# Order of the queries around the context product, with M one step earlier

## The diff under test

TensorE now makes KC columns 0 and 1, KC column 2, queries 0, KC column 3, queries 1. ScalarE takes the high half of KC ahead of the high half of queries 0 and the exponential of queries 1, VectorE its low half ahead of the subtraction of queries 1. In the steps of the loop VectorE takes the sum of a pair ahead of the next pair's subtraction instead of behind it. The steps of M (`out_weights`, `m_rows`, high and low half) stand one step of the loop earlier, and the low halves of the value matrix and of M stand behind `q_total` or `q_subtract` of their step. `values` stands ahead of `y_pair` in its step. The PSUM banks of the queries and the two waits that hang on them follow the new order.

```diff
--- before.py
+++ after.py
@@ -27,7 +27,7 @@
 
 
 K_BANKS = [(2, 3), (0, 1)]
-Q_BANKS = [(0, 1), (0, 1), (0, 1), (2, 3), (0, 1), (2, 3), (0, 1), (2, 3)]
+Q_BANKS = [(0, 1), (0, 1), (2, 3), (0, 1), (2, 3), (0, 1), (2, 3), (0, 1)]
 KC_BANK = 2
 H_BANK = 4
 GATE_BANK = 6
@@ -544,11 +544,11 @@
                         split_weight(i)
                 if a:
                     q_exponent(a, 0)
-                    q_exponent(a, 1)
-                    q_high(a, 0)
                     act.wait_ge(kc_ready, a.at(1, 1))
                     nc.scalar.activation(kc[:, HI, :, :], ps[:, KC_BANK:KC_BANK + 2, :], ACT.Copy,
                                          scale=1.0 / (S_K * S_C)).then_inc(kc_hi, 1)
+                    q_high(a, 0)
+                    q_exponent(a, 1)
                 if f:
                     for t in range(CC):
                         act.wait_ge(ht_ready, f.at(2, t + 1))
@@ -559,7 +559,7 @@
                     if s == 3:
                         act.wait_ge(bd_f, a.at(1, 1))
                         nc.scalar.activation(bd[:, HI, :], bdf, ACT.Copy).then_inc(bd_hi, 1)
-                    if s == 7:
+                    if s == 6:
                         act.wait_ge(m_read, a.at(4, 4))
                         nc.scalar.activation(mm[:, HI, :, :], mf, ACT.Copy).then_inc(m_hi, 1)
                     q_exponent(a, s)
@@ -805,10 +805,10 @@
                 if a:
                     q_subtract(a, 0)
                     q_total(a, 0)
-                    q_subtract(a, 1)
                     dve.wait_ge(kc_hi, a.at(1, 1))
                     low(kc[:, LO, :, :], ps[:, KC_BANK:KC_BANK + 2, :], 1.0 / (S_K * S_C),
                         kc[:, HI, :, :]).then_inc(kc_split, 1)
+                    q_subtract(a, 1)
                 if f:
                     for t in range(CC):
                         dve.wait_ge(ht_hi, f.at(2, t + 1))
@@ -823,18 +823,18 @@
                             in0=ps[:, M_BANK, :].rearrange("p (j d) -> p j d", j=HC), scalar=1.0 / S_W,
                             in1=pairmask[:, :].unsqueeze(1).to_broadcast([P, HC, P]),
                             op0=ALU.mult, op1=ALU.mult).then_inc(bd_f, 1)
-                    if a and s == 4:
+                    if a and s in (4, 5):
+                        m_rows(a, s - 4)
+                    if a:
+                        q_total(a, s - 1)
+                    if a and s == 3:
                         dve.wait_ge(bd_hi, a.at(1, 1))
                         nc.vector.tensor_tensor(bd[:, LO, :], bdf, bd[:, HI, :], ALU.subtract).then_inc(bd_split, 1)
-                    if a and s in (5, 6):
-                        m_rows(a, s - 5)
-                    if a and s == 7:
+                    if a and s < PAIRS:
+                        q_subtract(a, s)
+                    if a and s == 6:
                         dve.wait_ge(m_hi, a.at(1, 1))
                         nc.vector.tensor_tensor(mm[:, LO, :, :], mf, mm[:, HI, :, :], ALU.subtract).then_inc(m_split, 1)
-                    if a and s < PAIRS:
-                        q_subtract(a, s)
-                    if a:
-                        q_total(a, s - 1)
                     if f and s >= 3:
                         finish_y(f, s - 3)
                 if f and not a:
@@ -950,9 +950,9 @@
                     if not f:
                         pe.wait_ge(w_lo, 4)
                     pe.wait_ge(z1_split, a.at(2, 2))
-                elif s in (1, 2):
-                    pe.wait_ge(q_sub, a.at(8, s))
-                elif s == 3:
+                elif s == 1:
+                    pe.wait_ge(q_sub, a.at(8, 1))
+                elif s == 2:
                     pe.wait_ge(kc_split, a.at(1, 1))
                 else:
                     pe.wait_ge(q_sub, a.at(8, s - 1))
@@ -1000,7 +1000,7 @@
                 if p == 0:
                     pe.wait_ge(m_split, a.at(1, 1))
                 elif p == 1:
-                    pe.wait_ge(q_sub, a.at(8, 7))
+                    pe.wait_ge(q_sub, a.at(8, 8))
                 elif p >= 3:
                     pe.wait_ge(t_done, a.at(8, p - 2))
                 for q in range(2):
@@ -1040,10 +1040,10 @@
                     squares(f)
                 if a:
                     context(a, 0, 2)
+                    context(a, 2, 3)
                     q_pair(a, f, 0)
-                    context(a, 2, 3)
+                    context(a, 3, 4)
                     q_pair(a, f, 1)
-                    context(a, 3, 4)
                 if f:
                     for t in range(CC):
                         pe.wait_ge(hw_done, f.at(2, 2))
@@ -1054,12 +1054,12 @@
                 for s in range(2, PAIRS):
                     if a:
                         q_pair(a, f, s)
+                    if a and s == 2:
+                        values(a)
                     if f:
                         y_pair(f, s - 2)
-                    if a and s == 2:
-                        values(a)
-                    if a and s in (4, 5):
-                        out_weights(a, s - 4)
+                    if a and s in (3, 4):
+                        out_weights(a, s - 3)
                 if not f:
                     weight_sums()
                 for p in range(PAIRS):
```

## The program it belongs to

```python
qh = einsum('bcn,oc->bon', q, Wq).reshape(b, 8, 64, -1)     # q = layernorm(x)
kh = einsum('bcn,oc->bon', k, Wk).reshape(b, 8, 64, -1)     # k = v = ctx
vh = einsum('bcn,oc->bon', v, Wv).reshape(b, 8, 64, -1)
qh = softmax(qh, axis=-2) * 64 ** -0.5                      # over the 64 of a head
kh = softmax(kh, axis=-1)                                   # over the 2048 positions
context = einsum('bhdn,bhen->bhde', kh, vh)
out = einsum('bhde,bhdn->bhen', context, qh)
out = einsum('bcn,oc->bon', out.reshape(b, 512, -1), Wo) + bo
x = x + out / max(norm of out over channels, 1e-12) * g * 16
# second part, on z = layernorm(x), rows of 2048:
gate_probs = softmax(z @ gate_w.T); the top 2 of 8, renormalised
x = x + sum over e of weight[e] * (z @ lora_A[e].T @ lora_B[e].T)
```

## Where the time went without the edit

| what | value |
| --- | --- |
| time, median of 3 | 2398.89 us (2397.79 to 2400.26) |
| the profiled execution | 2402.34 us, span 2400.5 us, granted clock 0.958 |
| TensorE busy | 2194.6 us (91%) |
| VectorE busy | 1690.3 us (70%) |
| ScalarE busy | 1013.0 us (42%) |
| GpSimd busy | 1134.8 us (47%) |
| TensorE waits for the low half of the normalised x (L585, `opnd`) | 82.4 us in 17 waits |
| TensorE waits for the low half of M (L833, `ct_m`) | 44.5 us in 16 waits |

### One profiled run, no edit

How to read it: one execution, slowest core, us unless ns; L and a number is a source line. 1 busy time by engine, 2 the same in 40 slices (tenths; PEclk the granted TensorE clock), 3 DMA queues, 4 the chain that set the end, 5 groups by cost and what they waited for, 6 DMA issues and landing times.

```text
span 2400.5 us, 41412 instructions
## 1 busy us (share of the span) xinstructions
PE 2194.6 (91%) x17264; PEld 1489.0 (62%) x17264; DVE 1690.3 (70%) x2728; ACT 1013.0 (42%) x1393; POOL 1134.8 (47%) x802
## 2 busy tenths in 40 slices
PE   4679999999999999999999989999999999999996
PEld 1455766657566665756666566675756666566664
DVE  5667767677686777768677776777668677776762
ACT  5345353443534444353453524435353443524430
POOL 0074472635537164462626437164562626437163
PEclk8799999999999999999999999999999999999997
DMA  9357374674747467283755738467384755737350
GB/s 290 101 106 167 71 175 95 168 135 106 158 97 176 97 144 172 65 182 89 176 123 117 157 92 180 96 151 158 74 175 92 182 112 132 147 98 169 62 132 36
DMA packets 695691, 315.50 MB, mean 131 GB/s; under 512 B 668880, under 2 KB 669264, under 8 KB 687184
## 3 DMA queue, kind: packets, MB, share of 16 engines
q1 hardware_dynamic: 695504, 312.86, 57.5%
HBM read 111.48 MB, written 33.55 MB: 60 GB/s over the span
## 4 chain that ended last, share of the span: by engine, by line
PE 49%; DVE 26%; DMA 7%; ACT 6%; POOL 6%; issue 4%; SPq 2%; POOLq 0%; DVEq 0%; ACTq 0%
PE ps L867 13%; PE ps L869 13%; PE ps L868 13%; DMA kq<-kx 7%; DVE kx L585 4%; PE ps L915 3%; PE ps L911 3%; DVE ke L724 3%; DVE qmx L720 3%; PE ps L912 3%; DVE opnd L585 3%; DVE qsum L730 3%; POOL kx L360 2%; POOL ke L355 2%; DVE stage L652 1%
## 5 line engine op out<-in xcount | busy, mean ns | idle before, releaser
L355 POOL TENSOR_TENSOR ke<-ke,qrcp 128x1024 f32<-128x1024 f32 x128 | 243.9, 1905 | 604.1 <-DVE qrcp L736 604.1
L867 PE MATMUL ps<-ct_m,kq 128*128 128x256 f16 x1024 | 289.4, 283 | 52.8 <-DVE ct_m L833 44.5
L867 PE MATMUL ps<-kq,ct_m 128*128 128x128 f16 (+1 forms) x1536 | 315.8, 239 | 15.2 <-ACT ke L440 15.2
L868 PE MATMUL ps<-kq,ct_m 128*128 128x128 f16 (+1 forms) x1536 | 315.4, 238 | 0.0
L869 PE MATMUL ps<-kq,ct_m 128*128 128x128 f16 (+1 forms) x1536 | 315.1, 238 | 0.0
L867 PE MATMUL ps<-xh,wb 128*128 128x256 f16 x1024 | 280.9, 274 | 12.4 <-DVE x2t L741 9.4
L461 ACT ACTIVATE ke<-ke 128x1024 f32<-128x1024 f32 x128 | 135.1, 1056 | 372.2 <-DVE ke L724 372.2
L868 PE MATMUL ps<-ct_m,kq 128*128 128x256 f16 x1024 | 289.3, 283 | 0.0
L869 PE MATMUL ps<-ct_m,kq 128*128 128x256 f16 x1024 | 288.7, 282 | 0.0
L360 POOL TENSOR_TENSOR kx<-ke,kx 128x1024 f16<-128x1024 f32 x128 | 279.4, 2183 | 19.5 <-ACT kx L474 19.4
L474 ACT ACTIVATE kx<-ke 128x1024 f16<-128x1024 f32 x128 | 135.2, 1056 | 361.5 <-DMA kq<-kx 244.4
(11 more groups left out here) (153 smaller groups left out, 5361.5 us busy)
## 6 DMA issues: line engine op xcount, KB each, us to landing
stage<-in_x SPq DMA_DIRECT2D x32, 1024.0 KB, 5.9
x2t<-in_xt SPq DMA_DIRECT2D x64, 512.0 KB, 4.7
out<-x2t SPq DMA_DIRECT2D x64, 512.0 KB, 5.2
stage<-in_ctx SPq DMA_DIRECT2D x30, 1024.0 KB, 6.6
wb<-in_aT SPq DMA_DIRECT2D x1, 4096.0 KB, 17.6
x2t<-in_bT SPq DMA_DIRECT2D x2, 2048.0 KB, 15.1
kq<-kx SPq DMA_TRANSPOSE x256, 4.4
stage<-in_ctx SPq DMA_DIRECT2D x3, 512.0 KB, 6.4
```

Of the source, the lines that this page charges most:

```text
L355: nc.gpsimd.tensor_tensor(e, e, r, ALU.mult).then_inc(q_nrm, 1)
L867: nc.tensor.matmul(acc, l_hi, r_hi, start=first, stop=False)
L868: nc.tensor.matmul(acc, l_hi, r_lo, start=False, stop=False)
```

## A guess before measuring

It took TensorE as nearly full, losing time at two places each turn: a ceiling of 10.8 us, 7.6 us after what is given back, times 15 turns 114 us. It predicted 2286 us, range 2255 to 2325 us.

## Timing with the edit

The kernel now needs 5.4% less time.

The changed kernel takes 2269.02 us (median of 4 runs, 2266.87 to 2269.43) against 2398.94 us before: 129.9 us less, a ratio of 0.9456 (95% interval 0.944 to 0.9473). In the profiled execution TensorE was busy 2135.0 of 2267.0 us (94%), with a granted clock of 0.985. Its busy time fell by 59.6 us with the same 17264 matmuls, its idle time by 73.9 us. From gate to gate (L711, the gate's last step) a turn is 135.1 us on average over 14 turns, where it was 143.5 us.

The account below looks back on a forecast made before the run.

Parts of the forecast that it names:

- Two gaps, covered by moved work: TensorE before queries 0 and before the outputs: idle 3.97 and 2.8 us, slow work 2.5 and 1.5 us, ceiling 10.8 us a turn.
- The second slow stretch as a price of the wait for M: TensorE around the outputs: besides the 2.8 us wait, a clock of 0.95 of 30.5 us, some 1.5 us of work.
- The clock's 2.5 us as a gain of its own: Queries 0 on TensorE: 12 matmuls take 5.0 us at clock 0.81, half at full clock, so about 2.5 us a turn.
- M early since no transposition holds its high half: Before the outputs: M, a step earlier and not behind a high half awaiting a transposing DMA, is split before TensorE needs it.
- What is given back: New waits each turn: about 1.7 us for expert activations, 0.5 us for KC's low half, about 1 us for sums.
- 1.7 us for the expert activations: Exponential of queries 1 ahead of the expert activations' high half: VectorE and the first y pair wait about 1.7 us.
- 0.5 us for the low half of KC: At queries 2: they wait about 0.5 us for the low half of KC.
- 1 us for the sums: Sums directly behind their exponentials: VectorE idles up to 0.5 us in two or three steps, about 1 us.
- The strongest way to a slower kernel: Sums await exponentials held behind high halves awaiting transposition: six steps cost 12.6 us against 7.6, about 2470 us; slower: 0.04.

## Review

### Why the prediction was right, and where its steps were off

The main cause of the 129.9 us (2398.9 to 2269.0 us) is that TensorE, nearly full, no longer idles or runs slowly at two places of each turn: before the first pair of queries (queries 0), and before the output product, which needs M, the small matrix made of context and output weights. ScalarE makes the high float16 half of each tensor and VectorE mostly the low one. With the changed front alone (the product of keys and context, KC, ahead of queries 0) it took 2357.7 us, 41.0 us of it; with the changed loop alone (M one step earlier, each sum ahead of the next subtraction) 2322.4 us, 76.3 us of it. With M back in its old steps of the changed kernel, but its low half behind the last subtraction of the queries, it took 2342.3 us, 73.3 us more. That is 15.4 us less than with the front alone; the order of the sums, of the value product and of M's low half differs between these two. With M early, the order of the sums alone is worth 6.0 us (2275.0 us with the old one).

**Two gaps, covered by moved work: right.** The prediction took 3.97 us of idle time and 2.5 us of slow matmuls around queries 0, and 2.8 and 1.5 us around the first output, 10.8 us a turn. After the change neither wait is left, the clock reads 1.00 in both stretches (0.64 and 0.83 before), and TensorE's idle times of one turn, from the context products on, fell from 7.26 us (3.97, 0.21, 2.76, 0.32) to 3.39 us. With about 2.5 + 1.7 us of slow work, this gives 8.1 of the 8.4 us by which the turn got shorter (143.5 to 135.1 us); the prediction had 7.6.

**The second slow stretch as a price of the wait for M: only in part.** With the front alone changed TensorE still waited 2.78 us for M, yet the clock read 1.00 in the 10 us around that wait, where it had read 0.83. Four turns later in the same execution it read 0.83 again (1686 to 1696 us), behind a wait of 2.76 us. So the same wait came with and without a slow stretch; why is not shown. With M late it waited 3.99 us, and then the clock read 0.71 in these 4 us:

```profile
1122.00:1126.00 4.00, 3.65 (x24) 2.86 (x25) 2.90 (x6) 0.00 (x0) 1.49 (x1) 0.71 1.06 253
```

Of the 74.4 us by which the profiled span of that run is longer than the changed kernel's, 38.1 are TensorE's busy time, as its matmuls ran slower, and 36.3 its idle time.

**The clock's 2.5 us as a gain of its own: wrong as a separate term, right in the sum.** In the slow stretch matmuls of 512 columns started every 0.43 us, and after the change every 0.22 us: the levels of 1.2 and 2.4 GHz. The Trainium skill, "TensorE: Matmul & The Clock Gate", section "Wait — 56ns, not 53.3ns?", gives 426.7 and 215.7 ns for them, and the trace agrees. But with 16 idle-filling matmuls in the old order, at full clock, the kernel gained only 8.2 us, since queries 1 waited 1.63 us for VectorE, which was busy with the gate (the expert choice) of the other half, the second part of the batch before. By the rows the 2.5 us count here because the last column of KC also moved ahead of queries 1: counted from the last step of the gate, queries 1 start 0.6 us earlier with 5.3 us more work done. That is 5.9 us of the 6.5 us that gap and slow stretch held. No run moved that column alone.

**M early since no transposition holds its high half: the forecast right, its reason not the one that decides.** Before, M's high half stood behind a high half of queries that a transposing DMA had held:

```profile
1150.23 1.06 ACT L474 ACTIVATE kx<-ke 128x1024 f16<-128x1024 f32 x1 [3.28 <-DMA kq<-kx]
1151.19 1.04 ACT L564 ACTIVATE ct_m<-ct_m 128x1024 f16<-128x1024 f32 x1
```

That hold need not go for M to be in time. With M early under the old order of the sums, ScalarE's waits for the transposing DMA sum to 326.6 us, more than the 244.4 us of before, and TensorE did not wait for M (2275.0 us). Nor is its going enough: with M late under the new order such waits sum to 9.0 us in the whole execution, and TensorE waited 3.99 us for M, as its low half stood behind VectorE's last subtraction and then ran beside GpSimd for 2.89 us. One step earlier is enough for M; whether it was also needed once nothing held the high half is open, since that run put the low half of M behind the subtraction too.

**What is given back: about the right size, from other places.** Predicted were 1.7 us for the expert activations, 0.5 us for the low half of KC and 1 us for the sums. Measured were 1.18 and 0.28 us of TensorE, 0.45 us that queries 1 wait for their bank, and 1.48 us of a y pair (an output pair of the other half). The 1 us for the sums was not seen as such: VectorE idled 0.53 us before three of them, and no wait of TensorE ended on one. The y pair's wait the prediction had not: M's low half takes 2.90 us where it took 1.22 us, and the y pair's bank is freed behind it. With the old order of the sums it took 1.16 us and this wait was 0.67 us.

**The strongest way to a slower kernel: it did not come.** It had exponentials held behind high halves that await a transposition, for about 2470 us. ScalarE's waits for the transposing DMA fell from 244.4 to 66.9 us; in the loop of the turn looked at VectorE's idle time before a sum is 0.53 us at most. Each of the 128 exponentials had idle time of ScalarE before it that a subtraction ended, so none was held by a high half.

**Left out of the sum:** the first turn, which has no other half. It became 7.2 us shorter too (the gate's last step at 241.3 before and 234.1 us after). The prediction counted 15 turns at 7.6 us, 114 us. With the first turn and 0.8 us more in each of the others the sum comes to 133 us, as the two profiled spans differ by 133.5 us.

One point stays open: the two halves give 12.6 us more together than their single gains sum to (41.0 + 76.3 = 117.3 us). Each half alone also shortens the first turn by about 7 us (the gate's last step at 234.7 and 234.0 us), which stands in both. In the turns looked at, TensorE's idle times rose by 0.7 us with the front alone (7.92 us) and fell by 2.5 us with the loop alone (4.02 and 0.75 us), while both together take 3.9 us away. The front alone wins 5.9 us by queries 1, but gives back 2.52 us before the first y pair, a wait that is 1.18 us once the sums and the value product have their new order, and 1.4 us at the y pair behind the first output (1.69 us in place of 0.32). Against that, the second slow stretch of 1.7 us went with either change alone in that turn, and so counts in both. No run took these waits away one at a time.

### What to carry to other kernels

Where a nearly full engine has two waits in a turn, closing the first can hand part of its gain to the next ones (here 41.0 us alone, with more idle time in the turn than before): follow the moved work to the next place where the other engine sets the pace. The place of a small instruction in an engine's order can be worth more than the order of the large ones: here one 0.63 us subtraction behind a 1.6 us sum cost 27.9 us, and M one step later, with its low half behind a subtraction, 73.3 us. An experiment that reorders is itself a new order, so read its waits before laying its time to the thing that it was meant to undo.

### What the runs showed of the hardware

Where a `tensor_tensor` of VectorE with both inputs in SBUF met one of GpSimd, they did not run side by side: the one that started second ended as if it had waited for the first. After the change, GpSimd's low half of queries, and VectorE's low half of M, which began at 1084.43 and took 2.90 us:

```profile
1084.12 2.13 POOL L360 TENSOR_TENSOR kx<-ke,kx 128x1024 f16<-128x1024 f32 x1
```

GpSimd ends at 1086.25, and VectorE at 1087.33, that is 1.08 us later, nearly the length that the instruction has when it does not wait (1.16 to 1.22 us). It took 2.89 to 2.90 us in all 16 turns. With the sums in their old order and the low half of the value matrices ahead of them, VectorE came first, and GpSimd's division, 1.90 us elsewhere, paid. VectorE, then GpSimd:

```profile
1089.07 1.16 DVE L837 TENSOR_TENSOR ct_m<-ct_m 128x1024 f16<-128x1024 f32 x1
```

```profile
1089.23 2.75 POOL L355 TENSOR_TENSOR ke<-ke,qrcp 128x1024 f32<-128x1024 f32 x1 [1.22 <-DVE qrcp L736]
```

The Trainium skill, "GPSIMD Engine Reference", section "8. Key points", states that GpSimd shares its SBUF interfaces with VectorE, with contention against VectorE instructions of two SBUF inputs. These instructions have two such inputs, and the trace agrees. VectorE's subtraction of the maximum, with one input in PSUM, was not held: 95 of its 128 instances in the changed kernel began while GpSimd ran, and took 1.22 to 1.23 us. VectorE, then GpSimd:

```profile
1078.11 1.23 DVE L724 TENSOR_TENSOR ke<-ps,qmx 128x1024 f32<-128x1024 f32 x1
```

```profile
1077.07 1.90 POOL L355 TENSOR_TENSOR ke<-ke,qrcp 128x1024 f32<-128x1024 f32 x1 [1.35 <-DVE qrcp L736]
```

How much a kernel gains that keeps the two apart was not tried.
